# Edge features through the full TensorE array from stacked high and low halves, third feature part, earlier index copy

## The diff under test

- The gathered and picked node rows hold [low | high] (destination, `node_d`) and [high | low] (source, the new `hsrc_d`) halves. One matmul with a full 128-column weight tile gives source high over source low, and one per 128 edges gives destination low over destination high: 3 feature matmuls in place of 6.
- `feat` gets a third part. ScalarE copies parts 0 and 1 in one instruction as before, and then source high and destination high into part 2 with two 64-partition instructions.
- Layer 1 and the linear part of layer 2 use weights stacked twice (`w1_src`, `w1_dst`, `lin_src`, `lin_dst`), which 8 new DMAs build once, ahead of the loop; their matmul counts and sizes stay.
- Two new DMAs write `hsrc_d` ahead of the loop; the block load of each group reads it.
- GpSimd copies the indices of a group one step before that group's gather, behind the gather of the group ahead of it and before `weigh`.

```diff
@@ sync
             sp.dma_start(node_d.rearrange("(b p) r -> p b r", p=P), node[:, :, :]).then_inc(s_nout, 16)
+            for half in range(2):
+                sp.dma_start(hsrc_d.rearrange("(b p) (a r) -> p b a r", p=P, a=2)[:, :, half, :],
+                             node[:, :, (1 - half) * (D // 2):(2 - half) * (D // 2)]).then_inc(s_nout, 16)
+            sp.wait_ge(s_wcopy, 1)
+            for part in range(2):
+                rows_to = slice(part * D, (part + 1) * D)
+                sp.dma_start(w1_src[rows_to, :, :], w1_hi[0:D, :, :]).then_inc(s_wdup, 16)
+                sp.dma_start(w1_dst[rows_to, :, :], w1_hi[D:P, :, :]).then_inc(s_wdup, 16)
+                sp.dma_start(lin_src[rows_to, :], lin_hi[0:D, :]).then_inc(s_wdup, 16)
+                sp.dma_start(lin_dst[rows_to, :], lin_hi[D:P, :]).then_inc(s_wdup, 16)
             sp.wait_ge(s_padkey, 1)
...
-                sp.dma_start(hblk[:, u, :], node_d[bass.ds(blk * P, P), 0:D]).then_inc(s_in[u], 16)
+                sp.dma_start(hblk[:, u, :], hsrc_d[bass.ds(blk * P, P), :]).then_inc(s_in[u], 16)
@@ gpsimd
-            def gather(g, i, u):
+            def stage_index(g, i, u):
                 if not (fixed(g) and g < SLOTS):
                     pool.wait_ge(s_rows[u], i * 32)
+                pool.tensor_copy(idx[:, u, :], sdst[:, bass.ds(g * TILES, TILES)]).then_inc(s_idx, 1)
+
+            def gather(g, u):
+                if not (fixed(g) and g < SLOTS):
                     pool.wait_ge(s_x, g - (SLOTS - 1))
                     pool.wait_ge(s_wgt, g - (SLOTS - 1))
-                    pool.sem_inc(s_seen, 1)
-                pool.tensor_copy(idx[:, u, :], sdst[:, bass.ds(g * TILES, TILES)]).then_inc(s_idx, 1)
                 pool.wait_ge(s_idx, g + 1)
...
             def step(i, u):
                 g = index(i, u)
                 if not (fixed(g) and g + SLOTS - 1 >= GROUPS):
-                    gather(g + SLOTS - 1, i if u == 0 else i + 1, (u - 1) % SLOTS)
+                    gather(g + SLOTS - 1, (u - 1) % SLOTS)
+                if not (fixed(g) and g + SLOTS >= GROUPS):
+                    stage_index(g + SLOTS, i + 1, u)
                 weigh(g, u % 2)
@@ scalar
-                act.activation(feat[:, s, :, :], ps_x[:, :, :], ACT.Copy).then_inc(s_feat, 1)
+                act.activation(feat[:, s, 0:2, :], ps_x[:, :, :], ACT.Copy)
+                for part in range(2):
+                    half = slice(part * D, (part + 1) * D)
+                    last = act.activation(feat[half, s, 2, :], ps_x[half, part, :], ACT.Copy)
+                last.then_inc(s_feat, 1)
@@ vector
-            link(dve.tensor_copy(node_h[:, :, 0:D], h32[:, :, :]))
-            link(dve.tensor_tensor(node_h[:, :, D:2 * D], h32[:, :, :], node_h[:, :, 0:D], ALU.subtract))
+            link(dve.tensor_copy(node_h[:, :, D:2 * D], h32[:, :, :]))
+            link(dve.tensor_tensor(node_h[:, :, 0:D], h32[:, :, :], node_h[:, :, D:2 * D], ALU.subtract))
@@ tensor
-                for part in range(2):
-                    cols = slice(part * D, (part + 1) * D)
-                    pe.matmul(ps_x[0:D, part, :], hblk[:, u, :].bitcast(F16)[:, cols], pick[:, u % 2, :],
-                              start=True, stop=True)
-                    for t in range(TILES):
-                        last = pe.matmul(ps_x[D:P, part, t * P:(t + 1) * P], rows[:, u, t, 0:D].bitcast(F16)[:, cols],
-                                         ident_h[:, :],
-                                         start=True, stop=True)
+                pe.matmul(ps_x[:, 0, :], hblk[:, u, :].bitcast(F16), pick[:, u % 2, :], start=True, stop=True)
+                for t in range(TILES):
+                    last = pe.matmul(ps_x[:, 1, t * P:(t + 1) * P], rows[:, u, t, 0:D].bitcast(F16), ident_h[:, :],
+                                     start=True, stop=True)
...
-                        pe.matmul(o, w1_hi[:, 2 * c + k, :], feat[:, f, 0, :], start=True, stop=False)
-                        pe.matmul(o, w1_hi[:, 2 * c + k, :], feat[:, f, 1, :], start=False, stop=False)
-                        last = pe.matmul(o, w1_lo[:, 2 * c + k, :], feat[:, f, 0, :], start=False, stop=True)
+                        pe.matmul(o, w1_src[:, 2 * c + k, :], feat[:, f, 0, :], start=True, stop=False)
+                        pe.matmul(o, w1_dst[:, 2 * c + k, :], feat[:, f, 1, :], start=False, stop=False)
+                        last = pe.matmul(o, w1_lo[:, 2 * c + k, :], feat[:, f, 2, :], start=False, stop=True)
...
+            pe.wait_ge(s_wdup, 8 * 16)
             features(0, 0, 0)
```

More of the change, by code:

```diff
@@ L76, in gnn_preln_kernel @@
     node_d = nc.dram_tensor("node_d", [BUCKETS * P, HROW], F32).ap()
+    hsrc_d = nc.dram_tensor("hsrc_d", [BUCKETS * P, D], F32).ap()
     with ExitStack() as ctx:
@@ L106, in gnn_preln_kernel @@
         w1_hi = sb("w1_hi", [P, HID_CHUNKS, P], F16)
+        w1_src = sb("w1_src", [P, HID_CHUNKS, P], F16)
+        w1_dst = sb("w1_dst", [P, HID_CHUNKS, P], F16)
         w1_lo = sb("w1_lo", [P, HID_CHUNKS, P], F16)
@@ L113, in gnn_preln_kernel @@
         lin_hi = sb("lin_hi", [P, VALS + HEADS], F16)
+        lin_src = sb("lin_src", [P, VALS + HEADS], F16)
+        lin_dst = sb("lin_dst", [P, VALS + HEADS], F16)
         lin_lo = sb("lin_lo", [P, VALS + HEADS], F16)
@@ L155, in gnn_preln_kernel @@
         pick = sb("pick", [P, 2, GROUP], F16)
-        feat = sb("feat", [P, 3, 2, GROUP], F16)
+        feat = sb("feat", [P, 3, 3, GROUP], F16)
         hid_hi = sb("hid_hi", [P, 2, PAIRS, 2, GROUP], F16)
@@ L201, in gnn_preln_kernel @@
         s_nout = sem("s_nout")
+        s_wdup = sem("s_wdup")
         s_blk = sem("s_blk")
@@ L307, in _ @@
             sp.wait_ge(s_pout, 32)
-            sp.wait_ge(s_nout, 16)
+            sp.wait_ge(s_nout, 48)
             sp.wait_ge(s_blkrow, 1)
@@ L362, in _ @@
             pool.wait_ge(s_sdst, 1)
-            pool.wait_ge(s_nout, 16)
-            def gather(g, i, u):
+            pool.wait_ge(s_nout, 48)
+            def stage_index(g, i, u):
                 if not (fixed(g) and g < SLOTS):
                     pool.wait_ge(s_rows[u], i * 32)
+                pool.tensor_copy(idx[:, u, :], sdst[:, bass.ds(g * TILES, TILES)]).then_inc(s_idx, 1)
+            def gather(g, u):
+                if not (fixed(g) and g < SLOTS):
                     pool.wait_ge(s_x, g - (SLOTS - 1))
                     pool.wait_ge(s_wgt, g - (SLOTS - 1))
-                    pool.sem_inc(s_seen, 1)
-                pool.tensor_copy(idx[:, u, :], sdst[:, bass.ds(g * TILES, TILES)]).then_inc(s_idx, 1)
                 pool.wait_ge(s_idx, g + 1)
@@ L389, in step @@
                 if not (fixed(g) and g + SLOTS - 1 >= GROUPS):
-                    gather(g + SLOTS - 1, i if u == 0 else i + 1, (u - 1) % SLOTS)
+                    gather(g + SLOTS - 1, (u - 1) % SLOTS)
+                if not (fixed(g) and g + SLOTS >= GROUPS):
+                    stage_index(g + SLOTS, i + 1, u)
                 weigh(g, u % 2)
+            for g in range(SLOTS):
+                stage_index(g, 0, g)
             for g in range(SLOTS - 1):
-                gather(g, 0, g)
+                gather(g, g)
             for g in HEAD:
@@ L964, in layer2 @@
                     cols = slice(t * P, (t + 1) * P)
-                    pe.matmul(o, feat[:, f, 0, cols], lin_hi[:, :], start=True, stop=False, skip_group_check=True)
-                    pe.matmul(o, feat[:, f, 0, cols], lin_lo[:, :], start=False, stop=False, skip_group_check=True)
-                    pe.matmul(o, feat[:, f, 1, cols], lin_hi[:, :], start=False, stop=False, skip_group_check=True)
+                    for part, w in enumerate((lin_src, lin_dst, lin_lo)):
+                        pe.matmul(o, feat[:, f, part, cols], w[:, :], start=(part == 0), stop=False,
+                                  skip_group_check=True)
                 pe.wait_ge(s_hid, g * PAIRS + 1)
```

## What the kernel has to compute

```python
h = jnp.maximum(_layernorm(x, axis=-1), 0.0)
row, col = (edge_index[0], edge_index[1])
e = jnp.concatenate([x[row], x[col]], axis=-1)            # x is h here; 128 features
g1 = _lrelu(jnp.einsum('ef,hgf->heg', e, gate_w1))        # 4 x 64 hidden
alpha = _lrelu(jnp.einsum('heg,hog->heo', g1, gate_w2))
a = pos[col][None, :, None] * jnp.exp(alpha)
rowsum = jax.vmap(seg)(a)                                 # seg: segment_sum by row
alpha_n = a * (1.0 / rowsum + 1e-16)[:, row]
m1 = _lrelu(jnp.einsum('ef,hgf->heg', e, msg_w1))         # 4 x 128 hidden
beta = _lrelu(jnp.einsum('heg,hog->heo', m1, msg_w2))
out = x_in + jnp.mean(jax.vmap(seg)(alpha_n * beta), axis=0)
```

## The kernel as it stood

| | |
|---|---|
| median of 3 runs | 4416.1 us |
| the profiled execution's own time | 4418.25 us |
| its span | 4416.1 us, mean granted TensorE clock 0.958 |
| busy, share of the span | TensorE 90%, VectorE 91%, ScalarE 65%, GpSimd 66% |
| chain that ended last | TensorE 89%, VectorE 8%, ScalarE 2% |

### One profiled run, no edit

One profiled execution on the slowest core, in us unless ns is written; L12 is line 12 of the kernel. 1 busy time (PEld: TensorE's weight loads), 2 busy tenths in 40 slices (PEclk: granted clock), 3 DMA queues, 4 the chain that ended last, 5 costly groups with the idle time before them and its releaser, 6 DMA issues.

```text
span 4416.1 us, 175977 instructions
## 1 busy us (share of the span) xinstructions
PE 3957.1 (90%) x58568; PEld 3512.5 (80%) x58568; DVE 4030.1 (91%) x8079; ACT 2867.5 (65%) x6018; POOL 2911.6 (66%) x3344
## 2 busy tenths in 40 slices
PE   0211699999999999999999999999999999999995
PEld 0211588888888888888888888888888888888885
DVE  8888789999999999999999999999999999999998
ACT  7111477777777676777677677767677776767774
POOL 0000477777777777777777777777777777777773
PEclk9655799999999999999999999999999999999998
DMA  1200111112121212122111212111112122211232
GB/s 34 16 0 0 32 35 35 36 36 35 35 35 36 35 36 36 35 35 36 35 35 36 35 35 35 36 35 35 36 36 35 36 36 35 36 36 36 35 36 28
DMA packets 310911, 145.23 MB, mean 33 GB/s; under 512 B 174745, under 2 KB 284002, under 8 KB 310882
## 3 DMA queue, kind: packets, MB, share of 16 engines
q1 hardware_dynamic: 257314, 89.39, 9.6%
q0 software_dynamic: 53248, 55.48, 9.4%
q10 hardware_dynamic: 320, 0.00, 0.0%
HBM read 140.92 MB, written 3.69 MB: 33 GB/s over the span
## 4 chain that ended last, share of the span: by engine, by line
PE 89%; DVE 8%; ACT 2%; issue 0%; DMA 0%; POOL 0%; SPq 0%; POOLq 0%; DVEq 0%; ACTq 0%
PE ps_a L947 14%; PE ps_a L948 12%; PE ps_a L949 12%; PE ps_b L957 6%; PE ps_b L955 6%; PE ps_b L956 6%; PE ps_s L991 6%; PE ps_s L992 5%; PE ps_x L932 4%; PE ps_b L966 4%; PE ps_b L967 4%; PE ps_b L965 4%; DVE key L561 3%; DVE key L562 3%; PE ps_x L935 2%; PE ps_a L917 1%
## 5 line engine op out<-in xcount | busy, mean ns | idle before, releaser
L375 POOL DMA_INDIRECT rows<-node_d,idx x1664 | 1910.1, 1148 | 949.7 <-POOL idx L371 675.9
L751 DVE SCALAR_TENSOR_TENSOR hid_lo<-ps_a,hid_hi 128x512 f16<-128x512 f32 x2496 | 1633.5, 685 | 6.9 <-ACT hid_hi L435 6.7
L435 ACT ACTIVATE hid_hi<-ps_a 128x512 f16<-128x512 f32 x2496 | 1395.4, 596 | 7.6 <-PE ps_a L949 3.0
L947 PE MATMUL ps_a<-feat,w_hi 128*128 128x256 f16 x4992 | 1371.2, 275 | 0.0
L948 PE MATMUL ps_a<-feat,w_hi 128*128 128x256 f16 x4992 | 1362.7, 273 | 0.0
L949 PE MATMUL ps_a<-feat,w_lo 128*128 128x256 f16 x4992 | 1362.7, 273 | 0.0
L446 ACT ACTIVATE vals_hi<-vals 128x524 fp32r<-128x524 f32 x832 | 532.3, 640 | 1064.3 <-POOL vals L382 1064.3
L957 PE MATMUL ps_b<-w_hi,hid_lo 128*128 128x64 f16 (+1 forms) x9984 | 924.9, 183 | 0.0
L956 PE MATMUL ps_b<-w_lo,hid_hi 128*128 128x64 f16 (+1 forms) x9984 | 921.4, 183 | 0.0
L955 PE MATMUL ps_b<-w_hi,hid_hi 128*128 128x64 f16 (+1 forms) x9984 | 920.7, 183 | 0.0
L382 POOL TENSOR_TENSOR vals<-beta,vals 128x512 f32<-128x512 f32 x832 | 877.7, 1055 | 48.4 <-DVE vals L769 26.0
(11 more groups left out here) (166 smaller groups left out, 6335.0 us busy)
## 6 DMA issues: line engine op xcount, KB each, us to landing
place_bc<-place_d SPq DMA_DIRECT2D x832, 64.0 KB
hblk<-node_d SPq DMA_DIRECT2D x832, 32.0 KB
rows<-node_d,idx POOLq DMA_INDIRECT x1664
node_d<-node SPq DMA_DIRECT2D x1, 1625.0 KB, 20.8
out_dram<-xc SPq DMA_DIRECT2D x1, 1536.0 KB
splace<-in_src_dram SPq DMA_DIRECT2D x1, 768.0 KB
sdst<-in_dst_dram SPq DMA_DIRECT2D x1, 768.0 KB
w<-in_L_gnn_msg_w_dram SPq DMA_DIRECT2D x1, 256.0 KB, 2.7
```

Source lines behind the costliest of these rows:

```text
L375: pool.indirect_dma_start(out=rows[:, u, t, :], out_offset=None, in_=node_d, in_offset=bass.IndirectOffsetOnAxis(ap=idx[:, u, t:t + 1], ax ...
L435: act.activation(hid_hi[:, s, c, :, :], ps_a[c][:, :, :], ACT.Relu).then_inc(s_hids, 1)
L751: dve.scalar_tensor_tensor(hid_lo[:, s, c, :, :].rearrange("p a g -> p (a g)"), ps_a_flat[c], 0.0, hid_hi[:, s, c, :, :].rearrange("p a g ...
L947: pe.matmul(o, w1_hi[:, 2 * c + k, :], feat[:, f, 0, :], start=True, stop=False)
```

## Measured

The edit saved 3.9% of the run time.

The changed kernel takes 4244.5 us (median of 4 runs, 4244.12 to 4250.58) against 4416.2 us before: 171.7 us less, a ratio of 0.9614 (95% interval 0.9597 to 0.963). The direction was as predicted; the size was larger, and 4244.5 lies just under the range of 4250 to 4395 us. One execution of a later experiment, the one with the index copy put back, ran at a mean granted clock of 0.77 and took 4908.7 us; its other three took 4255.1 to 4256.7 us at 0.96, as all other runs here.

The account below looks back on a forecast made before the run. TensorE was taken to set the main loop's pace, with VectorE next. From 4416.2 us, 0.13 us a group over 832 groups saves 108 us and new DMAs add some 5 us: 4313 us, range 4250 to 4395.

Parts of the forecast that it names:

- the two switches: TensorE's entry to and exit from half tiles around the feature matmuls: 0.13 to 0.22 us a group, 108 to 183 us saved.
- the discount: Main loop: VectorE's load and waits take part of the larger saving, so 0.13 us a group counted, 108 us in all.
- the next floor: Main loop: VectorE, busy 0.93 of a period, about 4.3 us a group, limits the pace after TensorE.
- the wait that the earlier index copy removes: GpSimd's 0.81 us wait ahead of the gather: the index copy moves away from it, so the product comes earlier.
- A small term: Ahead of the loop: the new DMAs may add some 5 us.
- the probable 0.6: ScalarE's two extra copies in a group: probably about 0.6 us together, at most 1.16, against 1.35 us idle.
- the slower case: Copies delay the first relu, VectorE then TensorE wait: 0.1 us more a group, about 4500 us; slower given 0.10.

## Looking back

### Why the predicted gain was right in kind and too small in size

**What caused the gain.** TensorE stopped changing between half tiles and full tiles twice in each of 832 groups, while it streams as many feature columns as before. Entering half tiles cost 0.09 us (the matmul ahead of them held the engine for 0.22 us and now 0.13), leaving them 0.11 us (0.34 us from the first feature matmul to layer 1, now 0.23). With the feature matmuls alone cut back into half tiles, and everything else as changed, the program took 4410.5 us, against 4244.5 with full tiles and 4416 before. With only one pair of matmuls in half tiles it took 4409.8 us (one execution); with six full-tile matmuls in place of three, 4248.0 us. So the two switches cost, not the number of matmuls or weight loads, nor how many of them use half tiles.

The Trainium skill, TensorEngine Tiling (Array Packing), section "Key Properties", says that changing the tiling mode, and not just the tile, drains TensorE. This case's trace agrees: 0.09 us ahead of the first half-tile matmul and 0.11 us behind the last are lost, and both go when every matmul is full. In the trace the load of the first full weight tile behind the half tiles starts together with its matmul (both at 2103.07 us), and after the change 0.06 us ahead of it (2101.62 and 2101.68 us); no run tells how much of the 0.11 us is this late load.

**Where the microseconds went.** From the first feature matmul to the last, the main loop took 3873.3 us before and 3688.5 us after the change, 184.8 us less. With half tiles and all else as changed it took 3857.2 us. So 168.7 us are the full tiles, which fits 0.20 us a group times 832, or 166 us, and 16.1 us are the other parts of the change. With the index copy alone put back in front of its gather the loop took 3701.4 us, so that copy is some 13 of the 16. These differences are good only to some 5 us: two profiles of the same loop gave 3688.5 and 3693.9 us. The loop starts 11.0 us later than before, and 184.8 less 11.0 are the 174 us by which the profiled execution became shorter; the medians differ by 171.7.

**The step that failed: the discount.** The prediction put the two switches at 0.13 to 0.22 us a group, which was right: 0.20. It then counted only 0.13 us, 108 us in all, because VectorE, busy for about 4.3 us a group, and its waits should take the rest as the next floor. They took nothing: a group went from 4.657 to 4.438 us, and TensorE is busy for 2300 of 2300 us after the change. Two things were wrong. First, a load of 4.3 us lies below the 4.44 us that the full saving gives, so it could not stop it. Second, the wait that filled the rest of VectorE's period, 146.9 us in 494 groups or 0.30 us each, was counted on to stay in part, and it vanished. VectorE's groups from 1700 to 4000 us, before and then after (count, busy us, mean ns, idle before):

```profile
L778 DVE TENSOR_TENSOR vals_lo<-vals,vals_hi 128x524 fp32r<-128x524 f32 x494 | 347.9, 704 | 146.9 <-ACT vals_hi L446 146.9
```
```profile
L810 DVE TENSOR_TENSOR vals_lo<-vals,vals_hi 128x524 fp32r<-128x524 f32 x518 | 365.4, 705 | 0.0
```

It is also gone with half tiles (0.0 us) and all but gone with the index copy put back (2.8 us), so neither the full tiles nor the earlier index copy is needed for that; what removed it was not isolated.

The forecast of 4313 us was 68.5 us too high. The discount is 58 us of that (166 less 108). The 16 us that the other parts of the change brought in the loop stood in the sum at nothing, though the prediction had named the wait that the earlier index copy removes. Against both stand 7 us by which the work ahead of the loop cost more than its 5; together that is 67 us. Without the discount alone, the sum would have come to about 4255 us, inside the stated range.

**VectorE's load fell as well.** It went from 2134.0/493.9 = 4.32 to 2160.2/518.3 = 4.17 us a group, although its instructions are the same. One instruction, the pick matrix, became 0.18 us shorter, which is more than the whole fall of 0.15. The same window, before and after:

```profile
L745 DVE TENSOR_SCALAR pick<-place_bc,iota_col 128x256 f16<-128x256 bf16 x493 | 239.1, 485 | 19.4 <-issue 14.1
```
```profile
L777 DVE TENSOR_SCALAR pick<-place_bc,iota_col 128x256 f16<-128x256 bf16 x518 | 156.5, 302 | 88.8 <-issue 55.8
```

485 ns became 302 ns with the same operands. Before, the pick matrix was made while GpSimd's product ran; the two timelines of one group of the kernel before:

```profile
2104.22 0.47 DVE L745 TENSOR_SCALAR pick<-place_bc,iota_col 128x256 f16<-128x256 bf16 x1
```
```profile
2103.53 1.06 POOL L382 TENSOR_TENSOR vals<-beta,vals 128x512 f32<-128x512 f32 x1
```

The product ran from 2103.53 to 2104.59 us. After the change a product ended at 2101.52 and the pick matrix ran from 2102.80, in 0.29 us. Inside one trace it is the same: of the 493 before, 490 overlapped a product and took 486 ns on average, and the 3 others 285 ns; with the index copy put back, 10 of 516 overlapped and took 609 ns, the others 295 ns. The slower pace is not the reason, since with half tiles the mean was 287 ns. So the length goes with the overlap; no run changed the overlap alone.

**A small term that was too small.** The DMAs ahead of the loop were put at 5 us. They cost about 12: the keys that the sort pads its list with waited on the same queue behind ten new DMAs, TensorE waited 12.8 us for them, and VectorE, which sorts, 11.6 us with it. With the keys issued first and nothing else altered the program took 4232.4 us, 12.0 us less.

**What held.** ScalarE's two extra copies were to fit into the 1.35 us a group in which it waited for GpSimd's product, and the way to a slower time was that they would not. They cost 0.78 us a group, more than the probable 0.6 but less than the slack, and neither TensorE nor VectorE waited for them to an extent that shows: VectorE's wait for the first relu is 5.7 us in 2000 us. The earlier index copy made some room for them: it takes GpSimd's wait of 0.8 us out of the chain ahead of the product. With the copy put back in front of its gather the program took 4256.3 us, 12 us more, ScalarE waited for the product 57.8 us in 2000 us instead of 12.0 (597.7 before the change), and VectorE waited now and then for the first relu (31 us in 2000 us), as the slower case had it, only far smaller.

**What stays open.** The earlier index copy is worth about 12 us in the changed kernel. Whether it is worth as much at the slower pace with half tiles, and what the remaining few of the 16 us are, was not run.

### What to carry to other kernels

Where TensorE sets the pace, look at the distance between the starts of the matmuls on both sides of every change of tile shape: 0.2 us for one visit to half tiles in a group of 4.6 us was 4% of the program, and stacking two halves into one full tile took it away without streaming a column less. Before a second engine's load is taken as the next floor, hold it against the pace that the full saving would give (here 4.3 against 4.44 us), and leave its waits out unless something says that they stay. Look also for an instruction in it whose mean is above its shortest (here 485 ns against 285): that part may give way. New DMAs for set-up belong behind the ones that somebody is waiting for on the same queue.

### What was not expected of the hardware

- One pair of half-tile matmuls cost as much as six (4409.8 and 4410.5 us).
- Twice the number of full-tile feature matmuls, down to 64 streamed columns each, cost no more than the spread of the executions: 4248.0 us in the median, against 4244.5 us with 4244.1 to 4250.6 without them.
- The two DMAs that write the stacked source rows, 800 KB each in pieces of 128 bytes, held SyncE's queue for 22.8 us when they stood directly behind the node rows. Part of that belongs to the node rows: the small DMA of the keys took 9.2 us to issue in the same place, and 11.1 us before the change, and the two writes behind it then 12.5 us. The first of the eight weight copies behind them took 5.8 us to issue, the others 0.6 us each.
